# Layer 1 of a two-layer graph network masks with the int8 bounds that layer 0 left in SBUF

**Trace summary.** How to read it: one execution, slowest core, us unless ns; L and a number is a source line. 1 busy time by engine, 2 the same in 40 slices (tenths; PEclk the granted TensorE clock), 3 DMA queues, 4 the chain that set the end, 5 groups by cost and what they waited for, 6 DMA issues and landing times. The chain is left out here.

```text
span 3907.5 us, 136362 instructions
## 1 busy us (share of the span) xinstructions
PE 3568.7 (91%) x57300; PEld 2484.9 (64%) x57300; DVE 3098.6 (79%) x3587; ACT 2546.7 (65%) x3746; POOL 2066.1 (53%) x1086
## 2 busy tenths in 40 slices
PE   6999999999999999999999999962889889889888
PEld 2656656656655665665565566531778778778767
DVE  6786887788688688788878868864989789789886
ACT  3666666666666666666666666642778778778777
POOL 1786777677687678777767867861011011011010
PEclk9999999999999999999999999986999899999999
DMA  6010010010001001001000000006112112112111
GB/s 220 3 35 19 14 35 19 14 41 14 19 14 41 14 14 41 14 19 36 19 14 20 35 14 19 19 12 237 44 55 65 55 44 76 55 44 76 44 48 40
DMA packets 137032, 162.43 MB, mean 42 GB/s; under 512 B 30032, under 2 KB 113872, under 8 KB 134352
## 3 DMA queue, kind: packets, MB, share of 16 engines
q1 hardware_dynamic: 135152, 152.91, 11.9%
q10 hardware_dynamic: 1248, 0.40, 0.1%
HBM read 119.48 MB, written 33.75 MB: 39 GB/s over the span
## 5 line engine op out<-in xcount | busy, mean ns | idle before, releaser
L277 POOL TENSOR_TENSOR psums<-probs 128x1024 f32<-128x1024 f32 x512 | 1288.5, 2517 | 625.4 <-ACT probs L381 620.6
L381 ACT ACTIVATE probs<-probs 128x1024 f32<-128x1024 f32 x1024 | 1083.6, 1058 | 813.4 <-DVE probs L857 791.9
L493 PE MATMUL ctx_ps<-probs,v_rows 64*32 64x512 f32 x16256 | 1482.8, 590 | 11.7 <-DVE seg_ctx L780 10.3
L857 DVE SCALAR_TENSOR_TENSOR probs<-sc_ps,clip_hi 128x1024 f32<-128x1024 f32 x1024 | 1225.1, 1216 | 219.5 <-PE sc_ps L480 208.4
L480 PE MATMUL sc_ps<-q_cols,k_cols 64*32 64x512 f32 x16384 | 1212.0, 591 | 47.7 <-DVE probs L857 44.3
L1412 PE MATMUL out_ps<-wh,e 128*128 128x257 f32 x4096 | 942.6, 387 | 114.6 <-DVE e L1549 110.9
L1412 PEld LDWEIGHTS out_ps<-wh,e 128*128 128x128 f32 x4096 | 782.9, 193 | 240.9 <-issue 74.2
L493 PEld LDWEIGHTS ctx_ps<-probs,v_rows 64*32 64x32 f32 x16256 | 662.6, 106 | 289.5 <-issue 189.0
L480 PEld LDWEIGHTS sc_ps<-q_cols,k_cols 64*32 64x32 f32 x16384 | 533.9, 106 | 341.9 <-issue 217.6
L487 PE MATMUL den_ps<-psums,ones 64*32 64x512 f32 x4064 | 600.0, 591 | 17.4 <-DVE seg_ctx L780 10.6
L288 POOL TENSOR_TENSOR ctx_t<-ctx_t,seg_ctx 128x1024 f32<-128x1024 f32 x224 | 536.7, 2396 | 56.6 <-DVE seg_ctx L780 56.6
(11 more groups left out here) (89 smaller groups left out, 3199.3 us busy)
## 6 DMA issues: line engine op xcount, KB each, us to landing
x_cols<-in_xT SPq DMA_DIRECT2D x8, 2048.0 KB, 7.8
probs<-in_adjT SPq DMA_DIRECT2D x16, 1024.0 KB, 8.3
x_rows<-in_x SPq DMA_DIRECT2D x32, 512.0 KB, 4.1
x<-res SPq DMA_DIRECT2D x32, 512.0 KB, 2.9
x_in<-x SPq DMA_DIRECT2D x32, 512.0 KB, 5.6
e<-in_adjT SPq DMA_DIRECT2D x16, 1024.0 KB, 11.4
x_res<-x SPq DMA_DIRECT2D x32, 512.0 KB, 4.8
out<-h SPq DMA_DIRECT2D x32, 512.0 KB, 3.2
```

Source lines behind the costliest of these rows:

```text
L277: pool.tensor_tensor(psums[:, q % 2, pair, :], probs[:, (SJ * q) % RING, pair, :], probs[:, (SJ * q + 1) % RING, pair, :], ALU.add).then_i ...
L381: act.activation(probs[:, n % RING, pair, :], probs[:, n % RING, pair, :], ACT.Exp, scale=DH ** -0.5).then_inc(s_exp, 1)
L493: return pe.matmul(ctx_ps[quad(h), z, :], v_rows[head_rows(r), n % JB, at:at + QUAD], probs[head_rows(r), n % RING, h, :], start=start, st ...
L857: dve.scalar_tensor_tensor(out=probs[:, n % RING, pair, :], in0=sc_ps[:, p, :, :], scalar=-LIM, in1=clip_hi[:, j, c * CW:(c + 1) * CW][:, ...
```

**Timings so far.**

| quantity | value |
|---|---|
| time, median of 3 runs | 3909.18 us (3906.64 to 3912.08) |
| profiled execution: time / span | 3909.21 / 3907.5 us |
| mean granted TensorE clock | 0.968 |
| TensorE matmul busy | 3568.7 us (91%) |
| VectorE busy | 3098.6 us (79%) |
| ScalarE busy | 2546.7 us (65%) |
| GpSimd busy | 2066.1 us (53%) |
| first instruction of layer 1 | 2641.57 us |

**Reference program.**

```python
# layer 0
scores = clip(q @ k.T / sqrt(64), -10, 10); scores = where(adj == 0, -10, scores)
out = softmax(scores) @ v @ Wo.T + bo + x
x = layernorm(x + (layernorm(out) * gamma + beta))
# layer 1
Wh = x @ W;  s_i = Wh @ a1;  s_j = Wh @ a2
e = leaky_relu(s_i[:, None] + s_j[None, :], 0.2)
e = where((adj > 0) | eye(N), e, -inf)
x = layernorm(x + elu(softmax(e) @ Wh))
```

**Modification.** The int8 bounds are moved to a buffer that both layers see (`edges`), and layer 1 no longer loads the adjacency nor makes a mask. Masking takes `min(max(bound, 0), weight)`. The maxima take `min(bound, term)`; for that the terms are scaled by the norm of `W a2`, as a third extra column of the projection, so that they stay within the bounds, and the row operations scale back. GpSimd sets the diagonal of all 16 blocks at the start, and computes the power for the scale. The second-half maxima of the first batch move from the front of layer 1 into its chunk 0. On GpSimd the power of the norm comes ahead of the second half's reduce in chunk 0. The positions of the maxima, of the epilogue and of the projections within the steps move, and the last three steps of a chunk, not one, finish the right pair of output banks first. At the end of layer 0 the inverse denominators, the segments' scaling and the projection come earlier in the lists of ScalarE, VectorE and GpSimd.

```diff
-def layer0(nc, x, xT, adjT, wqT, wkT, wvT, woT, bq, bk, bv, bo, gamma, beta, x1):
+def layer0(nc, x, xT, adjT, wqT, wkT, wvT, woT, bq, bk, bv, bo, gamma, beta, clip_hi, x1):
...
 
             def tail(b):
                 sum_segment(b, SEGS - 1, 0)
-                add_segment(b, SEGS - LAG - 1)
                 sum_segment(b, SEGS - 1, 1)
+                for q in range(SEGS - LAG - 1, SEGS):
+                    add_segment(b, q)
                 inverse_deviation(b, NC - 2, 1)
-                for q in range(SEGS - LAG, SEGS):
-                    add_segment(b, q)
                 inverse_deviation(b, NC - 1, 0)
                 inverse_deviation(b, NC - 1, 1)
 
...
             def tail(b):
+                for q in range(SEGS - LAG, SEGS):
+                    invert(b, q)
                 for t in range(T):
                     norm(b, NC - 2, t, 1)
-                for q in range(SEGS - LAG, SEGS):
-                    invert(b, q)
                 for which in range(2):
                     for t in range(T):
                         norm(b, NC - 1, t, which)
...
             def tail(b):
                 c = NC - 1
                 times_gamma(b, c - 1, 1)
-                for half in range(2):
-                    add_x(b, c - 1, half)
+                add_x(b, c - 1, 0)
+                normalise(b, SEGS - LAG)
+                add_x(b, c - 1, 1)
                 for t in range(T):
                     stats(b, c - 1, t)
+                normalise(b, SEGS - 1)
+                variance(b, c - 1, 1)
                 add_bo(b, c, 0)
                 add_bo(b, c, 1)
-                variance(b, c - 1, 1)
+                for t in range(TO):
+                    add_projection(b, c, t, LAST + t)
                 add_beta(b, c, 0)
                 add_beta(b, c, 1)
-                for q in range(SEGS - LAG, SEGS):
-                    normalise(b, q)
-                for t in range(TO):
-                    add_projection(b, c, t, LAST + t)
                 variance(b, c, 0)
                 for half in range(2):
                     times_gamma(b, c, half)
...
-def layer1(nc, x1, adjT, W, a, s_d, rows_d, out):
+def layer1(nc, x1, edges, W, a, s_d, rows_d, out):
     B, N, F = x1.shape
     KB = F // P
     JB = N // P
     NC = N // CW
     T = CW // P
     STEPS = NC * JB
+    LIM = CLIP * (F // HEADS) ** 0.5
+
+    NORMED = 0.98 * LIM / F ** 0.5
...
-    EARLY = 1
-    INV_AT, ELU_AT, RES_AT, STATS_AT, OFFSET_AT = 2, 5, 7, 8, 10
-    SQUARE_AT = 8
+    EARLY = 3
+    INV_AT, ELU_AT, RES_AT, STATS_AT, OFFSET_AT = 3, 6, 6, 8, 12
+    SQUARE_AT = 7
     SCALE_AT, EXP_AT, NORM_AT = 3, 3, 12
-    MAX_AT = (9, 42)
-    ROWS_AT = (51, 15)
+    MAX_AT = (11, 43)
+    ROWS_AT = (51, 20)
     FIFTHS_AT = 45
...
-    uses_at = [1 + 29 * u // USES for u in range(USES)]
+    uses_at = [1 + 26 * u // USES for u in range(USES)]
...
-    max_at = {(0, j): MAX_AT[0] + 28 * j // JB for j in range(JB)}
-    max_at.update({(1, j): MAX_AT[1] + 32 * j // JB for j in range(JB)})
-    AT_START = sum(max_at[1, j] < STEPS for j in range(JB))
-
-    def maxima(b, n, more):
+    max_at = {(0, j): MAX_AT[0] + 25 * j // JB for j in range(JB)}
+    max_at.update({(1, j): MAX_AT[1] + 37 * j // JB for j in range(JB)})
+    by_chunk_1 = [j for j in range(JB) if max_at[1, j] < STEPS + JB]
+
+    def maxima(b, n, more, prev):
+        later = [(following(b), half, j) for (half, j), at in max_at.items() if at == n and more]
+        if not prev:
+
+            return [(b, 1, j) for i, j in enumerate(by_chunk_1) if i * JB // len(by_chunk_1) == n] + later
         due = [(b, half, j) for (half, j), at in max_at.items() if at == n + STEPS]
-        return due + [(following(b), half, j) for (half, j), at in max_at.items() if at == n and more]
+        return due + later
...
-        mask = sb("mask", [P, JB, N], BF16)
...
-        wh = sb("wh", [P, 2, JB, F + 3])
+        wh = sb("wh", [P, 2, JB, F + 4])
...
-        w_ext = sb("w_ext", [P, KB, F + 2])
+        w_ext = sb("w_ext", [P, KB, F + 3])
...
-                for i, (q, c) in enumerate(pieces):
-                    if i >= 4:
-                        sp.wait_ge(s_mask, i - 3)
-                    if i in (2, 3):
-                        sp.wait_ge(s_prep, prep.index(("x", i - 2, KB - 1)) + 1)
-                        load_piece((0, 0), i)
-                    sp.dma_start(stages[i % 4].rearrange("p (a i) -> p a i", a=4),
-                                 adj_v[c, q]).then_inc(s_adj[i % 4], 16)
-                    if i == 7:
-                        spread_own((0, 0))
-                    if i == 11:
-                        make_rows((0, 0), 0, True)
+                for g in range(2, NC):
+                    sp.wait_ge(s_prep, prep.index(("x", g - 2, KB - 1)) + 1)
+                    load_piece((0, 0), g)
+                spread_own((0, 0))
+                make_rows((0, 0), 0, True)
                 load_chunk((0, 0), 0)
                 load_chunk((0, 0), 1)
                 load_first_pieces((0, 0))
...
             def set_diagonal(j):
-                diag = mask[:, j, j * P:(j + 1) * P]
-                pool.affine_select(out=diag, in_=diag, compare_op=ALU.not_equal, fill=0.0,
+                diag = edges[:, j, j * P:(j + 1) * P]
+                pool.affine_select(out=diag, in_=diag, compare_op=ALU.not_equal, fill=LIM,
                                    base=0, pattern=[[-1, P]], channel_multiplier=1).then_inc(s_diag, 1)
 
             def prologue():
                 for j in range(JB):
-                    if j % 4 == 0:
-                        pool.wait_ge(s_mask, pieces.index((j // 4, j // 4)) + 1)
                     set_diagonal(j)
-                    if j == JB // 2 - 1:
-                        reduce((0, 0), 0)
+                pool.wait_ge(s_norm2, 2)
+                pool.tensor_tensor(inv_norm[:, :], norm2[:, :], minus_half[:, 0:1], ALU.pow).then_inc(s_inv, 1)
+                reduce((0, 0), 0)
 
             def steps(b, chunks, prev, more):
                 for c in chunks:
-                    if c == 0:
-                        reduce(b, 1)
                     if c == NC - 1 and more:
                         reduce(following(b), 0)
                     if prev:
                         inverse_deviation(*chunk_before(b, c))
+                    if c == 0:
+                        reduce(b, 1)
 
...
                 for u in range(USES):
+                    if u == first_product:
+                        pe.wait_ge(s_sq2, 1)
+                        pe.matmul(out_ps[:, 0, 0:KB], ones[:, :], wa_sq[:, :], start=True, stop=True)\
+                          .then_inc(s_norm2, 1)
+                        pe.wait_ge(s_wa, 2 * KB + 1)
                     prepare((0, 0), u)
...
-            def mask_piece(i):
-
-                q, c = pieces[i]
-                dve.wait_ge(s_adj[i % 4], 16 * (i // 4 + 1))
-                dve.tensor_scalar(mask[:, 4 * q:4 * q + 4, c * CW:(c + 1) * CW],
-                                  stages[i % 4].rearrange("p (a i) -> p a i", a=4), 0, -BIG, ALU.is_le, ALU.mult)\
-                   .then_inc(s_mask, 1)
+            def scaled_terms():
+
+                dve.wait_ge(s_wa, 2 * KB)
+                dve.tensor_tensor(wa_sq[:, :], w_ext[:, :, 1], w_ext[:, :, 1], ALU.mult).then_inc(s_sq2, 1)
+                dve.wait_ge(s_norm2, 1)
+                dve.tensor_scalar(norm2[:, :], out_ps[:, 0, 0:1], out_ps[:, 0, 1:2], TINY, ALU.add, ALU.add)\
+                   .then_inc(s_norm2, 1)
+                dve.wait_ge(s_inv, 1)
+                dve.tensor_scalar(w_ext[:, :, 2], w_ext[:, :, 1], inv_norm[:, 0:1], NORMED, ALU.mult, ALU.mult)\
+                   .then_inc(s_wa, 1)
+                dve.tensor_scalar(unscale[:, :], norm2[:, :], inv_norm[:, 0:1], 1.0 / NORMED, ALU.mult, ALU.mult)\
+                   .then_inc(s_wa, 1)
 
             def fifths(b):
                 p = b[1] % 2
...
 
             def maximum(b, half, j):
                 p = b[1] % 2
-                own, of = best[:, half, :], mask[:, j, half * HW:(half + 1) * HW]
+                own, of = best[:, half, :], edges[:, j, half * HW:(half + 1) * HW]
                 dve.wait_ge(s_prepread, count(b, USES, taken(j)))
                 if j == 0:
 
                     dve.wait_ge(s_all, count(b, 2, half + 1))
-                    dve.tensor_scalar(own, of, wh[:, p, 0, 1:2], None, ALU.add).then_inc(s_best[half], 1)
+                    dve.tensor_scalar(own, of, wh[:, p, 0, 2:3], None, ALU.min).then_inc(s_best[half], 1)
                 else:
                     dve.wait_ge(s_best[half], count(b, JB, j))
-                    dve.scalar_tensor_tensor(out=own, in0=of, scalar=wh[:, p, j, 1:2], in1=own,
-                                             op0=ALU.add, op1=ALU.max).then_inc(s_best[half], 1)
+                    dve.scalar_tensor_tensor(out=own, in0=of, scalar=wh[:, p, j, 2:3], in1=own,
```

(89 more changed lines are left out.)

**Predicted.** TensorE was taken as layer 1's busiest engine, losing time to waits: 84 (batches) + 29 (front) + 10 (layer 0's end) = 123 us, so 3909 - 123 = 3786 us; predicted 3788 us, range 3764 to 3820.

**Outcome.** Run time went down by 3.7%.

The kernel after takes 3764.5 us (median of 3760.1, 3764.5 and 3766.5; one disturbed execution is left out), the kernel before 3907.9 us (median of four). The ratio is 0.963, 95% interval 0.9611 to 0.9649: 144 us less, where 121 were forecast. 0.963 x 3907.9 = 3763.3 us lies just under the range's lower end of 3764; the median lies half a microsecond above that end.

What follows compares the result with a forecast made beforehand.

Steps and rivals of the forecast that it cites:

- The step that failed: VectorE's 15.0 us standstill at layer 1's norm offset, batches 1 to 7: priced at 12 us each, 84 us.
- A second step: Layer 1's second-half row operations: the later maxima leave the reduce time until step 20; no gain of its own counted.
- The front of layer 1: TensorE's 73.61 us wait for first weights: first products about 39 us sooner, 10 given back, 29 us stay.
- The ten given back: Layer 1's chunk 0: eleven second-half maxima, 15 us, come back where VectorE has 5.2 us free, costing 10 us.
- the sixteen first-half maxima: Front of layer 1: without the adjacency pieces they run back to back at 1.4 us each, ending 13 us sooner.
- Layer 0's end: TensorE's 12.27 us wait for an inverse denominator behind a norm in ScalarE's list: about 10 us go.
- The rival that would have made it slower: Layer 1: VectorE waits some 15 us a batch at row operations, chunk 0 takes back the front: 3920 us; slower 0.02.

**Why the time fell further than forecast.**

**The main cause is GpSimd's order in chunk 0.** With the norm's power ahead of the second-half reduce the kernel took 101.4 us less than the same kernel without it (3760.7 against 3862.1 us). With that order put into the kernel before it took 88 us less when nothing else was changed (3817.95 against 3906.0), and 95.8 us less beside later row operations (3801.9 against 3897.7); the row operations are the few VectorE operations that make the two rows of exponents from the reduced maxima. That is some two thirds of the 144 us. The prediction had named this wait: VectorE needs the power for the norm's offset and stands still in every batch from the second on, because GpSimd's list has the reduce first. It was right in that. GpSimd of the kernel before, 2895 to 2920 us, and the end of VectorE's wait:

```profile
2896.71 0.55 POOL L1234 TENSOR_TENSOR pool_tick<-one,minus_one 128x1 f32<-128x1 f32 x1 [30.47 <-DVE best L1462]
2903.17 3.24 POOL L1235 PARTITION_ALL_REDUCE highest<-best  x1 [5.91 <-issue]
2913.43 1.05 POOL L1240 TENSOR_TENSOR rstd<-var_eps,minus_half 128x4 f32<-128x4 f32 x1 [7.01 <-issue]
...
2914.51 0.16 DVE L1509 TENSOR_TENSOR nmr<-less_mean,rstd 128x4 f32<-128x4 f32 x1 [15.02 <-POOL rstd L1240]
```

The power needs 1.05 us, but stands behind some 16 us: a gap of 5.91 us, the reduce of 3.24 and a gap of 7.01. Its input `var_eps` was ready at 2895.1. VectorE stands still from 2899.5 to 2914.5, and everything behind that in its list waits too: the next maximum, the larger of the exponentials, the masking. In the kernel after the reduce comes behind the power:

```profile
2993.19 4.25 POOL L1237 TENSOR_TENSOR rstd<-var_eps,minus_half 128x4 f32<-128x4 f32 x1 [25.69 <-DVE var_eps L1512]
3003.32 2.16 POOL L1231 TENSOR_TENSOR pool_tick<-one,minus_one 128x1 f32<-128x1 f32 x1 [5.88 <-DVE best L1468]
3011.53 3.73 POOL L1232 PARTITION_ALL_REDUCE highest<-best  x1 [6.05 <-issue]
3033.17 4.29 POOL L1237 TENSOR_TENSOR rstd<-var_eps,minus_half 128x4 f32<-128x4 f32 x1 [17.91 <-DVE var_eps L1512]
```

The power takes 4.25 us here, beside a working VectorE, but VectorE needs it two steps later than before, and between 2800 and 3720 us no wait of VectorE for it is left.

The gaps are no operation of the list. Each begins with two `MODIFY_POOL_CONFIG` instructions on GpSimd's queue, the POOLq rows in this chain of waits of the kernel before:

```profile
2897.50 0.01 POOLq L1235
2897.51 5.67 issue
2903.17 3.24 POOL highest L1235
2906.41 0.08 POOLq L1240 x2
2906.50 6.93 issue
2913.43 1.06 POOL rstd L1240
```

The Trainium skill, GPSIMD Engine Reference, 2.1 Instruction dispatch, tells of about 6 us for loading code at the first call to a freshly loaded kernel, with no instruction to be seen in that time. The trace agrees in size ahead of the reduce (5.91 and 6.05 us); the gap behind it is longer, 7.01 us. The pair of instructions comes again in every batch of both kernels at the change from power to reduce and at the change back; that the gap is loading of code no run here shows by itself. Under the new order the gap behind the reduce falls into time in which GpSimd waits for VectorE anyway (17.91 us).

**The step that failed is the price of that wait.** The prediction took 12 us in each of seven batches, 84 us in all, from TensorE's idle time of 10.7 us and VectorE's of 15.0. Between the two kernels that differ in the order alone, the stretch of six batches (from batch 0's to batch 6's power of chunk 1) differs by 870.7 - 792.0 = 78.7 us, 13.1 each, and the stretch from there to the end, which holds the seventh wait, by 18.9 us: 97.6 us in place of 84. Two things were left out. One is that TensorE does not come out of the idle time as it went in; windows of the kernel before (window, us, busy PE, PEld, DVE, ACT, POOL, clock, DMA share, GB/s):

```profile
2896.00:2906.50 10.50, 10.50 (x51) 8.96 (x50) 3.49 (x4) 4.55 (x9) 3.79 (x2) 1.00 0.01 2
2906.50:2917.30 10.80, 0.14 (x1) 0.00 (x0) 2.76 (x4) 2.59 (x6) 1.05 (x1) 0.70 0.01 0
2917.30:2922.30 5.00, 4.95 (x16) 4.01 (x17) 5.00 (x5) 5.00 (x10) 0.00 (x0) 0.62 0.00 0
2922.30:2927.00 4.70, 4.70 (x24) 4.10 (x23) 4.62 (x8) 3.51 (x7) 0.00 (x0) 1.00 0.18 55
```

After 10.8 us without work the granted clock is 0.62 for 5.0 us, so mostly at 1.2 of its 2.4 GHz. In those 5.0 us it does 12 products and 4 transposes. At full clock the chain of waits of the same kernel shows 3.47 us for 16 products, so 2.6 for 12, and 0.44 for 4 transposes: 3.0 us. So the idle time costs 10.7 + 2.0 = 12.7 us; what makes 13.1 of it isn't seen in one line. The other is the last batch, where TensorE's idle time at this wait is longer, and the clock behind it lower:

```profile
3799.28 93.32 PE L1412 MATMUL out_ps<-wh,e 128*128 128x257 f32 x416 [14.69 <-DVE e L1549]
...
3799.20:3804.20 5.00, 4.92 (x12) 3.91 (x13) 4.93 (x9) 5.00 (x10) 0.00 (x0) 0.50 0.05 5
```

12 products take 4.9 us there instead of 2.6, so 17.0 of the 18.9 us are seen. This batch has no next one to prepare; that this makes the wait longer was not tried.

**A second step put a term at nothing: the row operations at step 20.** The prediction used the later step only as room for the later reduce. With that step changed alone in the kernel before it took 2 to 10 us less. Under the new order it took 16 us less (3817.95 to 3801.9), as the move takes away a wait for the reduce of up to 2.3 us a batch that the new order makes at step 15. In the profiles the batches gained 112.5 us in all, of which the order alone accounts for 97.6. The 14.9 left over are near the 13.6 us by which six batches grew shorter in the profile with the row operations moved alone; as its times fell by 6 us only, what each execution owes to them stays open.

**The front of layer 1 was a little smaller than forecast.** 29 us were forecast: 39 to the first product less 10 given back in chunk 0. The trace shows 34.0 less 9.6. The ten given back came as read from VectorE's free time in the first chunk. The forecast that the sixteen first-half maxima end 13 us sooner came true (13.8, counted from the first transfer). The five missing ones stand behind them, ahead of the first reduce: in the kernel before its gap is 6.0 us, and in the kernel after it is 10.8:

```profile
2673.39 0.19 POOL L1231 TENSOR_TENSOR pool_tick<-one,minus_one 128x1 f32<-128x1 f32 x1 [25.48 <-DVE best L1468]
2684.40 3.24 POOL L1232 PARTITION_ALL_REDUCE highest<-best  x1 [10.82 <-issue]
```

**Layer 0's end came about as forecast.** 10 us were forecast from TensorE's wait of 12.27 us for an inverse denominator. That wait went (0.88 us is left), and from layer 0's last exponential to layer 1's first transfer the profile after takes 11.3 us less. With the three lists put back the kernel took 6 to 8 us more, with some 10 us of uncertainty either way. So the whole is 97.6 + 14.9 from the batches, 24.4 from the front and 11.3 from layer 0's end, less 5.4 us that layer 0 took longer ahead of its end in this execution: 142.8 us between the two spans. That the time came within a microsecond of the forecast range's lower end owes something to luck: the batches alone brought 28.5 us more than forecast, and the front's missing 4.6 and those 5.4 us hid part of that.

**The rival that would have made it slower did not come.** It was that VectorE waits some 15 us a batch at the row operations, as the reduce is now later. In the kernel after, with the row operations at step 20, that wait shows once, in the last batch, with 8.5 us; with the new order alone and the row operations at step 15 it is up to 2.3 us a batch.

**The new places of the maxima, the epilogue and the projections brought nothing.** With all of them as before, and the rest of the change left in, the kernel took 3760.7 us, against 3764.5 with them. Nor did the int8 bounds change the price of VectorE's work: the masking takes 1217 ns with them and 1216 ns with bf16.

**What to carry to other kernels.**

When an engine that is seldom busy has a short operation that others wait for and a long one that has time, look at the order of its list before its speed: here exchanging two entries on GpSimd, with room for the later one, was worth some 100 of 144 us. Price such a wait by the period of the loop and not by the idle time of the busiest engine alone: the idle row said 10.7 us, the period of the batch lost 13.1 (some 2 us of it in the slower clock behind the idle time), and the last batch 18.9. Count what a shorter front gives together with where its work goes: without the second load of the adjacency and its masks the first product came 34 us sooner after layer 1's start, but the maxima that moved behind it took 10 back one chunk later. And before a difference of a few us between two profiles is put down to an edit, look how far the same stretch varies without it: layer 0 ahead of its end varied by 7 us.

**What the runs showed of the hardware.**

- GpSimd's gap ahead of its first reduce in layer 1 is 5.6 to 6.0 us in the four profiles in which layer 1 still loads the adjacency and 9.9 to 10.8 us in the four in which it does not. Its cause was not tried.
- A VectorE operation that runs beside GpSimd's reduce can take more than twice its time. VectorE's maxima (128 x 1024) take 1.28 us in the median, with bf16 and with int8, but this one, beside the reduce from 3011.53 in the kernel after, takes 2.92:

```profile
3012.07 2.92 DVE L1468 SCALAR_TENSOR_TENSOR best<-edges,wh,best 128x1024 f32<-128x1024 int8 x1
```

In the eight profiles every maximum above 1.4 us lies within a reduce and takes 2.91 to 2.96 us: 7 or 8 of 240 with GpSimd's old order, where the second half's reduce falls into VectorE's standstill, and 12 to 14 with the new one. That is why their mean is 1325 to 1332 ns under the old order and 1362 to 1375 under the new; the type does not matter (1325 with bf16 and 1326 with int8 under the old order).

- In the profile of the kernel before, two of six batches took some 8 and 6 us more than the others; both hold a turn of layer 1's loop. They didn't in the profile with the row operations at step 20, but the times fell by only 6 us, so the cause stays open.
